# Features of a routed feed-forward layer dealt over the partitions so that one expert-selection product serves a whole token block

**Profile.** One profiled execution on the slowest core, in us unless ns is written; L12 is line 12 of the kernel. 1 busy time (PEld: TensorE's weight loads), 2 busy tenths in 40 slices (PEclk: granted clock), 3 DMA queues, 4 the chain that ended last, 5 costly groups with the idle time before them and its releaser, 6 DMA issues.

```text
span 536.5 us, 9348 instructions
## 1 busy us (share of the span) xinstructions
PE 501.4 (93%) x3487; PEld 344.9 (64%) x3487; DVE 352.8 (66%) x618; ACT 290.0 (54%) x417; POOL 342.5 (64%) x275
## 2 busy tenths in 40 slices
PE   1789999999999999999999999898999889999996
PEld 0566756666667667665766766564567667777774
DVE  3765677567667667668756756675567867577653
ACT  3455654646554664655465566346657444565443
POOL 4445474973897696596679759536095675745553
PEclk9999999999999999999999999899999899999999
DMA  7500003201400600410050055008023000000000
GB/s 284 152 1 1 2 1 43 37 1 20 60 2 2 79 1 0 56 25 2 3 79 1 0 68 148 2 5 162 36 40 40 1 21 1 1 20 1 20 2 20
DMA packets 18508, 19.31 MB, mean 36 GB/s; under 512 B 2088, under 2 KB 13472, under 8 KB 18464
## 3 DMA queue, kind: packets, MB, share of 16 engines
q1 hardware_dynamic: 17264, 16.60, 17.3%
q10 hardware_dynamic: 1200, 2.12, 1.1%
HBM read 9.27 MB, written 1.05 MB: 19 GB/s over the span
## 4 chain that ended last, share of the span: by engine, by line
PE 80%; DVE 9%; ACT 3%; issue 3%; DMA 2%; POOL 1%; SPq 0%; POOLq 0%; DVEq 0%; ACTq 0%
PE bank_o L568 11%; PE double L640 11%; PE double L477 8%; PE double L545 7%; PE double L505 6%; PE bank_o L661 6%; PE bank_o L561 5%; PE double L490 5%; PE double L531 5%; PE double L535 4%; PE bank_s L589 3%; PE bank_o L602 3%; DVE nmax L976 2%; PE double L650 2%; PE double L516 1%
## 5 line engine op out<-in xcount | busy, mean ns | idle before, releaser
L976 DVE TENSOR_REDUCE nmax<-double 128x2 fp32r<-128x768 f32 x128 | 119.5, 955 | 48.3 <-PE double L505 48.3
L799 ACT ACTIVATE probs<-double 128x1024 f32<-128x1024 f32 x96 | 95.8, 1023 | 54.7 <-PE double L545 40.5
L1233 POOL TENSOR_TENSOR psum_keys<-probs 128x1024 f32<-128x1024 f32 x30 | 71.5, 2383 | 59.3 <-ACT probs L799 36.7
L1282 POOL TENSOR_TENSOR qk<-ffn_work,qk 128x512 fp32r<-128x512 f32 x55 | 71.2, 1295 | 50.5 <-ACT qk L864 50.3
L1237 POOL TENSOR_TENSOR psum_keys<-psum_keys,probs 128x1024 f32<-128x1024 f32 x30 | 71.6, 2387 | 1.2 <-ACT probs L799 1.2
L1243 POOL TENSOR_TENSOR o_raw<-o_raw,r_bc 128x512 f32<-128x512 f32 x32 | 40.8, 1284 | 44.3 <-DMA r_bc<-recip 44.2
L1097 DVE TENSOR_TENSOR ffn_work<-double,ffn_work 128x512 f32<-128x512 f32 x56 | 38.3, 686 | 40.0 <-PE double L640 30.3
L856 ACT ACTIVATE ffn_work<-double 128x512 f32<-128x512 f32 x56 | 33.5, 599 | 55.7 <-PE double L640 55.6
L568 PE MATMUL bank_o<-probs,v_sb 128*64 128x256 f32 x512 | 62.3, 385 | 0.0
L545 PEld LDWEIGHTS double<-qk 64*128 64x128 f32 x768 | 55.5, 187 | 4.1
L545 PE MATMUL double<-qk 64*128 64x256 f32 x768 | 56.8, 280 | 0.0
(11 more groups left out here) (170 smaller groups left out, 876.9 us busy)
## 6 DMA issues: line engine op xcount, KB each, us to landing
r_bc<-recip SPq DMA_DIRECT2D x64, 128.0 KB, 3.7
x_tok<-in_x SPq DMA_DIRECT2D x4, 256.0 KB, 6.7
ffn_work<-in_ctx SPq DMA_DIRECT2D x4, 256.0 KB, 9.1
out<-ffn_work SPq DMA_DIRECT2D x3, 256.0 KB, 2.3
ffn_work<-in_L_ffn_w_gate SPq DMA_DIRECT2D x1, 704.0 KB, 5.5
ffn_work<-in_L_ffn_w_up SPq DMA_DIRECT2D x1, 704.0 KB, 6.4
bv_room<-in_L_ffn_w_down SPq DMA_DIRECT2D x1, 704.0 KB, 5.4
psum_keys<-in_selector SPq DMA_DIRECT2D x1, 704.0 KB, 6.3
```

Of the source, the lines that this page charges most:

```text
L799: nc.scalar.activation(probs[:, gp % PSLOT, j, :, :], double_of("S", n)[:, :, :], ACT.Exp).then_inc(att["exped"], 1)
L976: nc.vector.tensor_reduce(nmax[:, gp % 2, c:c + DK + 1:DK], double_of("M", n)[:, :, 0:T], axis=AX.X, op=ALU.max, negate=True).then_inc(att ...
L1233: nc.gpsimd.tensor_tensor(total, at[:, 0], at[:, 1], ALU.add).then_inc(att["summed1"], 1)
L1282: nc.gpsimd.tensor_tensor(hid_parts[:, n % 3, 1, :], hid[:, n % 3, :], hid_parts[:, n % 3, 0, :].bitcast(F32), ALU.subtract).then_inc(ffn[ ...
```

**Starting point.**

- time before, median of 3 runs: 539.89 us (536.3 to 540.47)
- profiled execution: its own time, its span: 538.76 us, 536.5 us
- mean granted TensorE clock: 0.992
- TensorE matmul busy: 501.4 us (93%)
- VectorE, ScalarE, GpSimd busy: 352.8 (66%), 290.0 (54%), 342.5 us (64%)
- chain that ended last: TensorE 80%, VectorE 9%, ScalarE 3%
- routing products (L650): 44, of 376 to 650 ns, from 392.4 to 522.7 us
- low part of a chunk on GpSimd (L1282), mean of one: 1295 ns
- SiLU (L856) and high part (L864) on ScalarE, mean of one: 599 and 626 ns
- load of the experts' down weights, issue to landing: 5.4 us (704 KB)
- first SiLU on ScalarE: starts at 385.98 us, after 3.66 us idle; its table load (1.28 us) starts at 381.04 us

**Reference program.**

```python
x = x + tanh(g_ffn[0]) * ffn(layernorm(x))        # x: (2048, 128)

def ffn(x):                                       # E = 8 experts, top 2, F = 176 features each
    scores = softmax(x @ gate_w.T)
    topk_w, topk_i = top_k(scores, 2)
    topk_w = topk_w / (topk_w.sum(-1) + 1e-20) * 2.5
    combine = zeros((T, E)); combine[t, topk_i] = topk_w
    g = silu(einsum('td,edf->etf', x, w_gate)) * einsum('td,edf->etf', x, w_up)
    y = einsum('te,etd->td', combine, einsum('etf,efd->etd', g, w_down))
    return y + silu(x @ sw_gate) * (x @ sw_up) @ sw_down       # shared: 352 features
```

**Modification.** A routed chunk now takes 16 features (`FR`) of each of the eight experts, so partition p belongs to expert p // 16 in all of the 11 routed chunks. The selector is then one 128 x 128 matrix, and `route` runs once a block, into a bank that the 11 multiplications read in turn. Gate and up weights are dealt into this order by strided reads of the existing copies on ScalarE and VectorE, which are split in two instructions (routed and shared features); the down weights are dealt by their load, eight transfers of 16 partitions instead of one of 128. The selector's load (64 KB instead of 704 KB) and its conversion shrink with it. Three products a chunk for gate, up and down stay as they are.

```diff
@@ -35,6 +35,8 @@
 NJ = -(-FALL // P)
 FPAD = NJ * P
 NJE = FEX // P
+
+FR = P // E
 NSH = NJ - NJE
 LAST = FALL - (NJ - 1) * P
 CHUNKS = NBLK * NJ
@@ -55,7 +57,7 @@
 FT = 0.224
 F0 = PAIRS + 0.2
 
-assert FEX % P == 0 and BB == 2 and NPAIR % GRP == 0
+assert FEX % P == 0 and P % E == 0 and FE % FR == 0 and BB == 2 and NPAIR % GRP == 0
 
 
 
@@ -82,13 +84,13 @@
              "N": PAIRS, "S": 3 * PAIRS, "E": 3 * PAIRS, "A": 3 * PAIRS, "P": PAIRS // 2, "O": NGRP, "T": PAIRS, "Z": NBLK, "L": NBLK, "G": NBLK, "H": PAIRS,
              "Y": NBLK, "X": NBLK, "R": NGRP * RECIPS, "F": NBLK, "U": NBLK, "W": PAIRS, "D": 2 * PAIRS, "C": PAIRS, "B": PAIRS}
 
-FPE_TURN = {"G": 0.0, "U": 0.3, "P": -0.8, "R": 3.9, "D": 3.6, "Z": 17.5}
+FPE_TURN = {"G": 0.0, "U": 0.3, "P": -0.8, "R": 0.9, "D": 3.6, "Z": 17.5}
 FACT_TURN = {"L": 0.35, "A": 1.5, "Y": 17.0}
 FDVE_TURN = {"F": -6.0, "C": 0.2, "H": 0.68, "N": 4.0, "X": 17.9}
 FPOOL_TURN = {"B": 1.8}
-FUNITS = {"G": NJ, "U": NJ, "D": NJ, "L": NJ, "A": NJ, "H": NJ, "B": NJ, "R": NJE, "N": NJE, "P": 1, "Z": 1, "Y": 1, "F": SPLITS, "C": 1, "X": 1}
-
-LATE_PE = {**{("A", 3 * PAIRS - 3 + j): -0.1 + 0.02 * j for j in range(3)}, ("P", PAIRS // 2 - 1): -0.03, ("fP", 0): 1.4, ("O", NGRP - 2): 6.3, ("L", NBLK - 2): 7.4, ("G", NBLK - 2): 9.0, ("O", NGRP - 1): 19.5,
+FUNITS = {"G": NJ, "U": NJ, "D": NJ, "L": NJ, "A": NJ, "H": NJ, "B": NJ, "R": 1, "N": NJE, "P": 1, "Z": 1, "Y": 1, "F": SPLITS, "C": 1, "X": 1}
+
+LATE_PE = {**{("A", 3 * PAIRS - 3 + j): -0.1 + 0.02 * j for j in range(3)}, ("P", PAIRS // 2 - 1): -0.03, ("fP", 0): 1.4, ("fR", 0): 3.1, ("O", NGRP - 2): 6.3, ("L", NBLK - 2): 7.4, ("G", NBLK - 2): 9.0, ("O", NGRP - 1): 19.5,
            ("Z", NBLK - 1): 21.0, ("L", NBLK - 1): 28.8, ("G", NBLK - 1): 30.5}
 LATE_ACT = {("T", PAIRS - 1): 0.5, ("H", PAIRS - 6): 0.9, ("H", PAIRS - 5): 1.9,
             ("Y", NBLK - 1): 6.8, ("L", NBLK - 2): 7.8, ("X", NBLK - 2): 10.0, ("H", PAIRS - 4): 9.2, ("H", PAIRS - 3): 10.7,
@@ -124,7 +126,7 @@
     for kind, at in ffn.items():
         for blk in range(NBLK):
 
-            early = NSH if blk == NBLK - 1 and kind in "RN" else 0
+            early = NSH if blk == NBLK - 1 and kind == "N" else 0
             tasks += [(F0 + FT * (blk * NJ + u + at - early), "f" + kind, blk * FUNITS[kind] + u) for u in range(FUNITS[kind])]
     tasks = [(F0 + FT * late[kind, n] if (kind, n) in late else first.get((kind, n), t), kind, n) for t, kind, n in tasks]
     tasks += last
@@ -199,11 +201,11 @@
         brows = flat_p[0:NPAIR, 5 * HD + D:5 * HD + D + 2 * P].rearrange("j (n p) -> j n p", n=2)
         flat_v = v_sb[:, 0, :, :].rearrange("p c n -> p (c n)")
         flat_k = psum_keys[:, :, :, :].rearrange("p a b c -> p (a b c)")
-        raw_sel = flat_k[:, 0:FEX].rearrange("p (j f) -> p j f", j=NJE)
-        sel_sb = flat_v[:, 0:FEX // 2].bitcast(BF16).rearrange("p (j f) -> p j f", j=NJE)
-        parts_blk = flat_v[:, FEX // 2:FEX // 2 + BLK // 2].bitcast(BF16)
-        cT_route = flat_k[:, FEX:FEX + BLK // 2].bitcast(BF16)
-        rest = flat_k[:, FEX + BLK // 2:FEX + BLK // 2 + CH * E]
+        raw_sel = flat_k[:, 0:P]
+        sel_sb = flat_v[:, 0:P // 2].bitcast(BF16)
+        parts_blk = flat_v[:, P // 2:P // 2 + BLK // 2].bitcast(BF16)
+        cT_route = flat_k[:, P:P + BLK // 2].bitcast(BF16)
+        rest = flat_k[:, P + BLK // 2:P + BLK // 2 + CH * E]
         bv_bc = bv_room[:, 0:HD]
         wd_raw = bv_room[:, :].rearrange("p (j d) -> p j d", j=NJ)
         raw_ident = o_raw[:, 0, 0:P]
@@ -366,6 +368,11 @@
 
             return n // NJ * NJE + chunk(n)
 
+        def by_chunks(w):
+
+            return (raw_gu[:, w, 0:FEX].rearrange("p (e j r) -> p j e r", e=E, r=FR),
+                    [gu_w[w][:, part, 0:FEX].rearrange("p (j e r) -> p j e r", e=E, r=FR) for part in range(2)])
+
         def chunk_of(m):
             blk, i = divmod(m, NJE)
             return blk * NJ + (i if blk == NBLK - 1 else i + NSH)
@@ -416,15 +423,19 @@
                     if g == NGRP - 2:
 
                         after(sp, att["v_ready"], PAIRS - 1)
-                        sp.dma_start(wd_raw[:, 0:NJE, :], w_down.rearrange("e f d -> (e f) d")
-                                     .rearrange("(j p) d -> p j d", p=P)).then_inc(mid["wd_in"], 16)
+                        for e in range(E):
+                            sp.dma_start(wd_raw[e * FR:(e + 1) * FR, 0:NJE, :], w_down[e].rearrange("(j r) d -> r j d", r=FR)
+                                         ).then_inc(mid["wd_in"], 16)
                         sp.dma_start(wd_raw[:, NJE:NJ - 1, :], sw_down[0:(NJ - 1 - NJE) * P, :]
                                      .rearrange("(j p) d -> p j d", p=P)).then_inc(mid["wd_in"], 16)
                         sp.wait_ge(mid["wd_pad"], 1)
                         sp.dma_start(wd_raw[0:LAST, NJ - 1, :], sw_down[(NJ - 1 - NJE) * P:FS, :]).then_inc(mid["wd_in"], 16)
 
                         after(sp, att["den"], PAIRS // 2 - 2)
-                        sp.dma_start(raw_sel, selector).then_inc(mid["sel_in"], 16)
+
+                        sp.dma_start(raw_sel.rearrange("p (e r) -> p e r", e=E),
+                                     selector.rearrange("p j f -> p (j f)").rearrange("p (e f) -> p e f", e=E)[:, :, 0:FR]
+                                     ).then_inc(mid["sel_in"], 16)
 
                 for n, (b, cs) in enumerate(halves):
                     after(sp, ffn["y_out"], n)
@@ -641,14 +652,14 @@
                                                start=(k == 0), stop=(k == 2))
                     ins.then_inc(ffn[("gated", "upped")[w]], 1)
 
-                def route(m):
-                    if m == 0:
+                def route(b):
+
+                    if b == 0:
                         left(pe, *on_bank[4][-1])
                         pe.wait_ge(mid["sel_done"], 1)
-                    after(pe, ffn["cT_ready"], m // NJE)
-                    after(pe, ffn["hid_all"], m - 1)
-                    nc.tensor.matmul(bank_c[:, :], sel_sb[:, m % NJE, :], cT_route,
-                                     start=True, stop=True).then_inc(ffn["routed"], 1)
+                    after(pe, ffn["cT_ready"], b)
+                    after(pe, ffn["hid_all"], NJE * b - 1)
+                    nc.tensor.matmul(bank_c[:, :], sel_sb, cT_route, start=True, stop=True).then_inc(ffn["routed"], 1)
 
                 def down(n):
                     if n == 0:
@@ -835,10 +846,12 @@
                         after(act, att["q_proj"], PAIRS - 1)
                         after(act, att["k_proj"], PAIRS - 1)
                         after(act, att["v_proj"], PAIRS - 1)
-                    nc.scalar.activation(gu_w[w][:, 0, :], raw_gu[:, w, :], ACT.Copy).then_inc(mid["gu_hi"], 1)
+                    raw, parts = by_chunks(w)
+                    nc.scalar.activation(parts[0], raw, ACT.Copy)
+                    nc.scalar.activation(gu_w[w][:, 0, FEX:], raw_gu[:, w, FEX:], ACT.Copy).then_inc(mid["gu_hi"], 1)
 
                 def down_high():
-                    act.wait_ge(mid["wd_in"], 48)
+                    act.wait_ge(mid["wd_in"], 16 * (E + 2))
                     after(act, att["scored_t"], 3 * PAIRS - 1)
                     nc.scalar.activation(wd_parts[0], wd_raw, ACT.Copy).then_inc(mid["wd_hi"], 1)
 
@@ -1083,7 +1096,9 @@
 
                 def gate_up_low(w):
                     dve.wait_ge(mid["gu_hi"], w + 1)
-                    nc.vector.tensor_tensor(gu_w[w][:, 1, :], raw_gu[:, w, :], gu_w[w][:, 0, :].bitcast(F32),
+                    raw, parts = by_chunks(w)
+                    nc.vector.tensor_tensor(parts[1], raw, parts[0].bitcast(F32), ALU.subtract)
+                    nc.vector.tensor_tensor(gu_w[w][:, 1, FEX:], raw_gu[:, w, FEX:], gu_w[w][:, 0, FEX:].bitcast(F32),
                                             ALU.subtract).then_inc(mid["gu_lo"], 1)
 
                 def down_low():
@@ -1097,7 +1112,7 @@
                     nc.vector.tensor_tensor(hid[:, n % 3, :], bank_u[n % 2], sil[:, n % 2, :], ALU.mult).then_inc(ffn["hid_up"], 1)
 
                 def hid_routed(m):
-                    after(dve, ffn["routed"], m)
+                    after(dve, ffn["routed"], m // NJE)
                     n = chunk_of(m)
                     after(dve, ffn["hid_up"], n)
                     nc.vector.tensor_tensor(hid[:, n % 3, :], bank_c[:, :], hid[:, n % 3, :], ALU.mult).then_inc(ffn["hid_all"], 1)
@@ -1128,7 +1143,7 @@
 
                 def route_ready(b):
                     after(dve, ffn["parts_tr"], b)
-                    after(dve, ffn["routed"], NJE * b - 1)
+                    after(dve, ffn["routed"], b - 1)
                     nc.vector.tensor_copy(cT_route, bank_z[:, 0:BLK // 2].bitcast(BF16)).then_inc(ffn["cT_ready"], 1)
 
                 def result(b):
```

**Predicted.** The prediction took TensorE to bound the steady feed-forward stretches; 9.2 - 1.5 + 0.7 - 0.4 - 0.3 = 7.7 us off 539.9 gave about 532.2 us, range 528 to 537 us.

**Effect.** The edit saved 2.4% of the run time.

The changed kernel takes 526.92 us (median of 4 runs, 526.62 to 527.28) against 540.18 us before on the same chip. The ratio is 0.9756, 95% interval 0.9734 to 0.9779: 2.4% or 13.2 us less, where 7.7 us had been forecast. In a later session the same kernel took 527.11 us (6 runs, 525.57 to 530.40) beside 540.38 us, ratio 0.9754 (0.9736 to 0.9771).

A forecast was written before the change was run, and what follows sets the result against it.

The forecast's parts named there:

- TensorE bounds the steady stretches: Feed-forward layer, steady stretches: TensorE's products set the pace, 2.31 us a routed chunk, 2.08 us without the routing product.
- Forty products at 0.23 us, 9.2 us: Routed chunks of four blocks: removing ten of eleven routing products in each saves 9.2 us on TensorE.
- Less 1.5 us for a stretch in which VectorE is on the chain: Where VectorE works off a later block's routing, a few removed products are not path: 1.5 us off the gain.
- VectorE's waits for the product go too: Feed-forward layer: VectorE's waits for the routing product, 6.2 us, vanish; no term in the sum.
- The entry, +0.7 - 0.4 - 0.3 us, or nothing: Entry, around the first SiLU: the selector's shrunken conversion gives about 0.7 us; weight copies and loads cost 0.4 and 0.3 us.
- 0.4 us for the split copies: ScalarE before the last exponentials: split weight copies add fixed time, about 0.4 us.
- 0.3 us for the eight loads: Entry: eight down-weight loads at 0.68 us an issue land near 382.5 us, some 3 us late; 0.3 us charged.
- The way to a slower end, through eight slow loads: Entry: issues cost twice or more, down weights near 390 us, TensorE idles, clock falls; about 543 us; slower by over 1%: 0.05.

The follow-up runs named there:

- fp32r products alone: The changed kernel with forty extra fp32r products (128x512) of the identity and the normalised tokens, results unused, no waits added: 535.08 us, ratio 0.9907.

**Why the prediction missed: two gains priced at nothing.**

**The outcome and its cause.** The change makes the kernel 13.2 us faster (540.18 to 526.92 us), and forty removed routing products are the main cause, at 8.1 us: put back into TensorE's stream with no one waiting for them, they made the changed kernel take 535.06 us. The handshake that went with each product is the second cause. With products and handshake put back together the kernel took 538.20 us, 3.1 us more than with the products alone; with the handshake and no products it took 529.32 us, 2.4 us more than without either, though there the intervals overlap. The third is the dealing with its smaller selector, 1.3 us: with products and handshake back, the kernel was still 1.3 us under the kernel before on the same chip (ratio 0.9976, interval 0.9958 to 0.9995). 8.1 + 3.1 + 1.3 = 12.5 us. The 0.7 us that is missing is a difference between sessions: where the parts were put back, the kernel before took 539.49 us. By the ratios to the kernel before on the same chip the three are 9.1 us (0.9924 against 0.9756), 2.8 us (0.9976 against 0.9924) and 1.3 us, each known only to 1 to 2 us.

**TensorE bounds the steady stretches: right.** The chain was an unbroken run of its products, 2.30 us a routed chunk on average, and it still is, at 2.04 us.

**Forty products at 0.23 us, 9.2 us: right. Less 1.5 us for a stretch in which VectorE is on the chain: not borne out.** The products alone measured 8.1 us by medians and 9.1 us by ratios, with an interval of 1.6 us either way, so the total of 7.7 us is in reach of the noise. In the steady stretch a product costs 0.26 us, because its neighbours' steps shrink too (1.38 to 1.36 us for six, and on average 0.69 to 0.68 us for three). Five of the forty stood in VectorE's stretch, from the first routing logits to the first transpose back of a result. Traces in which the granted clock fell there must be compared with each other: 24.8 us twice without the products, 25.9 us with them. Where it did not fall, it took 23.7 us without, 24.4 and 24.9 us with them. That is 0.8 to 1.3 us more for five products, of which the forecast had taken off 1.5 us. With one or two traces of a kind this is a hint and not a price, but it gives no support to the deduction. A few products gave nearly nothing in another place: near 475 us, beside the routing of the next block, a chunk takes 2.33 us without its product and 2.30 us with it.

**"VectorE's waits for the product go too": seen and left without a price. This step failed.** The prediction named VectorE's 6.2 us of waits and put no term for them into its sum. They were one half of a two-sided wait. There is one bank for the routing matrix, so TensorE could not write chunk m's matrix before VectorE had multiplied chunk m-1, and VectorE could not multiply chunk m before TensorE had written it. In the list of turns the next gate and up products stand behind the product. Whenever VectorE falls behind, because it works off the routing of a later block, TensorE stands at the product ahead of them. The waits of the kernel before, from 385 to 536 us, had both halves:

```profile
DVE ffn_work L1103 <- PE double L650: 6.5, 20, 3.0
...
PE double L650 <- DVE ffn_work L1103: 3.0, 2, 2.5
```

The second row is the bottleneck's own: 3.0 us in two waits. In the kernel after neither row is left. Not all of the 3.0 us is the handshake's: the longer wait, 2.5 us, stands in VectorE's stretch, and there the kernel after waits as long for VectorE at a transpose (2.3 us). With the products and handshake back, the products near 475 us start unevenly (the timeline; L1117 is the second multiplication):

```profile
472.54 0.38 PE L661 MATMUL double<-psum_keys,v_sb 128*128 128x512 bf16 x1
...
474.81 0.39 PE L661 MATMUL double<-psum_keys,v_sb 128*128 128x512 bf16 x1
...
476.91 0.68 DVE L1117 TENSOR_TENSOR ffn_work<-double,ffn_work 128x512 f32<-128x512 f32 x1
...
477.73 0.38 PE L661 MATMUL double<-psum_keys,v_sb 128*128 128x512 bf16 x1 [0.45 <-DVE ffn_work L1117]
```

Their distances are 2.27 and 2.92 us. With the same products and no handshake, in the same place of the work (L651 is the extra product, here its weight loads):

```profile
472.80 0.10 PEld L651 LDWEIGHTS double<-psum_keys,v_sb 128*128 128x128 bf16 x1 [0.28 <-issue]
...
475.09 0.10 PEld L651 LDWEIGHTS double<-psum_keys,v_sb 128*128 128x128 bf16 x1 [0.26 <-issue]
...
477.41 0.10 PEld L651 LDWEIGHTS double<-psum_keys,v_sb 128*128 128x128 bf16 x1 [0.27 <-issue]
477.43 0.67 DVE L1120 TENSOR_TENSOR ffn_work<-double,ffn_work 128x512 f32<-128x512 f32 x1
```

2.29 and 2.32 us: VectorE's second multiplication (L1120) is as late here, and TensorE goes on, as it has two banks each for gate and up. From the first transpose back to the end, this run took 100.54 us and the one with the handshake 101.86 us. Of this 1.3 us, two chunks near 470 and 474 us account for 0.8 us: from the down products of one chunk to those of the next they take 2.55 and 2.90 us with the handshake and 2.31 us each without; one product more in the stretch is another 0.27 us. So that the handshake costs about 3 us is shown by the times, whose intervals don't overlap; where it costs them is shown for these 0.8 us. The trace with the handshake was the fastest of its ten runs (536.0 us), and where the others spent the rest is not in a trace. A slower clock explains at most 0.5 us of it: averaged over the runs it was 0.991 with the handshake and 0.992 without.

**The entry, +0.7 - 0.4 - 0.3 us, or nothing: wrong by 1.3 us.** The selector's conversion fell from 1.37 to 0.30 us, and nearly all of that was path: with it back at its old size, the stretch from the first gate product to the first routing logits took 21.55 us, against 20.58 us. The other 0.3 us of the 1.3 us has no place in a trace and is within the noise. The two charges against it (0.4 us for the split copies, 0.3 us for the eight loads) are not to be seen. The split copies of the gate weights take 1.37 and 0.51 us and overlap, so that the pair ends 0.08 us later than one copy of 1.69 us would, and VectorE's part (1.62 and 0.55 us against 2.02 us) 0.06 us later. The down weights had all landed when their conversion started, at 379.96 us, where 382.5 us had been forecast: the eight loads landed about 3.0 us after their issue, the one large load of before 5.4 us.

**The forecast of the way was right, the size was not:** 532.2 us with 528 to 537 us, measured 526.92 us, just outside. With the handshake at 3.1 us and the entry at 1.3 us the same sum gives 527.8 us. The way to a slower end, through eight slow loads, did not happen: they issued in 4.87 us, 0.61 us each.

**What stays open.** VectorE's stretch was 27.14 us in the trace of before and 24.44 us in the trace with products and handshake back, though both do nearly the same work there. Two things differ. VectorE's small routing operations last now 0.2 and now 1.2 us: the same 128x32 subtraction, a step in splitting the routing weights, took 1.29 us before, and 0.18 us in the other trace. And the granted clock fell in one and not in the other. The table has the three stretches of every trace and the clock in the windows of 6 us from 414 to 438 us in which it was not 1.00:

| kernel of the trace | first gate to logits | logits to first transpose back | from there to the end | clock |
|---|---|---|---|---|
| before | 22.56 us | 27.14 us | 101.82 us | 0.88, 0.83 |
| after | 20.58 | 24.81 | 93.70 | 0.89, 0.82 |
| after, later session | 20.61 | 23.66 | 93.71 | none |
| old selector | 21.55 | 24.78 | 93.71 | 0.98, 0.73 |
| products alone | 21.65 | 25.88 | 100.54 | 0.72 |
| fp32r products alone | 21.59 | 24.93 | 100.19 | none |
| products and handshake | 21.64 | 24.44 | 101.86 | none |
| handshake alone | 20.61 | 24.54 | 96.86 | 0.93, 0.78 (mostly in the last stretch) |

Each fall takes 1.7 us of full clock (an estimate: 6 us times what the two windows lack). It comes with and without the change; that the change makes it rarer is not shown. A kernel with two banks for the routing matrix, which would keep the products and loosen the handshake, was not run.

**What to carry to other kernels.**

When an instruction is removed from an engine that works through a fixed order, ask for two prices: its own time where that engine sets the pace, and the waits on both sides of it. Where a product writes a single buffer that another engine must have read first, and that engine must wait for the product, the pair moves in lockstep, and the idle rows of the "other" engine are the sign of it; look for the reverse row on the bottleneck. The two can be told apart by putting the product back with no wait, and the wait back with no product.

Count the removed instructions chunk by chunk. Where another engine set the pace they can give nothing, but that takes a trace of the kernel without them: the 1.5 us taken off here in advance found no support. Before two traces are compared in one stretch, compare the granted clock in it.

**What the runs showed of the hardware.**

The bf16 product between fp32r products starts together with its weight load. With forty bf16 products that wait for nobody, the queue of weight loads sat idle 0.26 to 0.28 us ahead of them in the rows above, and 9.9 us over 37 loads in all. With products and handshake it is the same (0.26 us ahead of the load and the product at 474.81 us). The fp32r product in the same place had no such idle time; its load of 0.19 us began 0.2 us ahead. "TensorE: Matmul & The Clock Gate" of the Trainium skill ("Step-by-step: what each phase is for") says that weight loads are pulled ahead of running matmuls when the row groups do not conflict or the load goes to the background weight buffer; the trace agrees for fp32r and shows no such lead for bf16 here. The chunk was 0.02 us longer with bf16 (2.30 against 2.28 us), which could not be seen in the time (535.06 and 535.08 us).

VectorE's 128x32 comparisons took 2.49 us for two while GpSimd ran its multiplications and subtractions without a gap, and 0.28 us for two 50 us later. In the kernel after, at 424 us:

```profile
424.40 1.29 POOL L1297 TENSOR_TENSOR qk<-ffn_work,qk 128x512 fp32r<-128x512 f32 x1 [0.32 <-ACT qk L877]
424.51 2.49 DVE L1087 TENSOR_TENSOR route_work<-iota_sb,route_work 128x32 f32<-128x32 f32 x2
425.66 1.29 POOL L1258 TENSOR_TENSOR o_raw<-o_raw,r_bc 128x512 f32<-128x512 f32 x1
```

And at 474 us:

```profile
471.94 1.29 POOL L1297 TENSOR_TENSOR qk<-ffn_work,qk 128x512 fp32r<-128x512 f32 x1 [0.38 <-ACT qk L877]
...
474.26 0.28 DVE L1087 TENSOR_TENSOR route_work<-iota_sb,route_work 128x32 f32<-128x32 f32 x2
...
475.08 1.29 POOL L1297 TENSOR_TENSOR qk<-ffn_work,qk 128x512 fp32r<-128x512 f32 x1 [1.85 <-PE bank_o L672]
```

In the first case they end with GpSimd's two instructions, at 427.0 us. In the second GpSimd runs nothing between 473.23 and 475.08 us. "SBUF — State Buffer" of the Trainium skill ("SBUF: two separate sides") says that VectorE with two SBUF inputs and a GpSimd instruction that reads SBUF exclude one another for a whole instruction; both rows agree: 1.25 us an operation against 0.14 us, or nearly one GpSimd instruction (1.29 us) more for each. This fits a stretch that VectorE's routing work sets and that varies from one execution to the next; no run here changed GpSimd's work, so it is not shown to be the cause.
